# Handling the tokens of the last block in four parts of 16 tiles instead of two halves of 32

**Profiler page.** How to read it: one execution, slowest core, us unless ns; L and a number is a source line. 1 busy time by engine, 2 the same in 40 slices (tenths; PEclk the granted TensorE clock), 3 DMA queues, 4 the chain that set the end, 5 groups by cost and what they waited for, 6 DMA issues and landing times.

```text
span 1988.2 us, 40979 instructions
## 1 busy us (share of the span) xinstructions
PE 1512.4 (76%) x11638; PEld 1331.7 (67%) x11638; DVE 1157.5 (58%) x3602; ACT 899.7 (45%) x2580; POOL 995.5 (50%) x999
## 2 busy tenths in 40 slices
PE   2999995599938897999676549997989756930681
PEld 1777774499837796999544448996889646830681
DVE  5899985478866875555697854334852126630423
ACT  1444443266525442444495524443754325830451
POOL 2999970767435400111000767773247752577663
PEclk9999995599978998999886659997999967975796
DMA  9970005277727512666410127886458544431864
GB/s 215 256 167 2 2 1 133 82 211 218 205 83 225 185 28 68 188 190 191 119 49 1 62 88 229 240 240 222 119 169 239 150 150 121 145 106 54 261 209 148
DMA packets 256314, 286.79 MB, mean 144 GB/s; under 512 B 53343, under 2 KB 192955, under 8 KB 254947
## 3 DMA queue, kind: packets, MB, share of 16 engines
q1 hardware_dynamic: 230419, 224.20, 41.0%
q0 software_dynamic: 25680, 59.97, 8.7%
HBM read 185.50 MB, written 82.82 MB: 135 GB/s over the span
## 4 chain that ended last, share of the span: by engine, by line
PE 20%; POOL 6%; DVE 6%; DMA 6%; issue 5%; SPq 4%; ACT 3%; DVEq 0%; POOLq 0%; ACTq 0%
PE psum L2171 6%; POOL dram_H_rows L1850 4%; PE psum L2194 3%; DMA Z_xt<-dram_H_rows 2%; PE psum L1441 2%; SPq L2295 2%; PE psum L2325 2%; POOL dram_F_result L2256 1%; PE psum L2335 1%; DMA Z_part<-dram_H_result 1%; PE psum L1433 1%; SPq L2437 1%; PE psum L1289 1%; DMA Z_part<-dram_F_result 1%; PE psum L2166 1%
## 5 line engine op out<-in xcount | busy, mean ns | idle before, releaser
L2171 PE MATMUL psum<-Z_xT,Z_wt_F 128*128 128x128 f32 (+1 forms) x1728 | 232.5, 283 | 23.5 <-DVE Z_hT L2241 12.3
L2171 PEld LDWEIGHTS psum<-Z_xT,Z_wt_F 128*128 128x128 f32 (+1 forms) x1728 | 206.6, 184 | 31.0 <-DVE Z_hT L2241 16.2
L2256 POOL DMA_INDIRECT dram_F_result<-Z_y,Z_place x144 | 144.5, 1003 | 131.7 <-ACT Z_y L2224 99.6
L1850 POOL DMA_INDIRECT dram_F_rows<-Z_XM,Z_F_rows x128 | 123.6, 966 | 161.4 <-DVE Z_F_rows L1690 121.0
L2401 POOL DMA_INDIRECT dram_H_result<-Z_y,Z_place x144 | 143.9, 999 | 120.2 <-ACT Z_y L2366 85.0
L2241 DVE TENSOR_TENSOR Z_hT<-Z_h,psum 128x384 f32<-128x384 f32 x144 | 79.7, 553 | 150.3 <-PE psum L2171 122.7
L830 POOL TENSOR_TENSOR all_X<-all_X,all_L_ffn_bo 128x128 f32<-128x128 f32 x64 | 29.1, 455 | 242.7 <-DVE D_lnb L120 242.7
L116 DVE BATCH_NORM_STATS2 all_STATS<-all_X 128x6 f32<-128x128 f32 x512 | 122.6, 284 | 35.9 <-DMA all_X<-in_x 7.7
L1850 POOL DMA_INDIRECT dram_H_rows<-Z_XM,Z_H_rows x128 | 122.7, 959 | 39.0 <-issue 38.1
L2313 PE MATMUL psum<-all_ident,Z_xt 128*128 128x128 f32 x144 | 32.7, 313 | 131.9 <-DMA Z_xt<-dram_H_rows 129.3
L2194 PE MATMUL psum<-Fw_w_down,Z_hT 128*128 (+1 forms) x864 | 121.5, 279 | 6.9 <-ACT Z_y L2224 6.8
(11 more groups left out here) (411 smaller groups left out, 4345.7 us busy)
## 6 DMA issues: line engine op xcount, KB each, us to landing
Z_wt_F<-in_L_ffn_tile SPq DMA_DIRECT2D x144, 341.0 KB
D_wt<-dram_D_weights SPq DMA_DIRECT2D x64, 514.0 KB, 3.5
B_wt<-in_L_ffn_tile SPq DMA_DIRECT2D x80, 258.0 KB
Hw_b_up<-Hw_w_up SPq DMA_DIRECT2D x144, 128.0 KB
dram_F_rows<-all_blank SPq DMA_DIRECT2D x1, 9504.0 KB, 66.7
dram_H_rows<-all_blank SPq DMA_DIRECT2D x1, 9504.0 KB, 82.0
Z_xt<-dram_F_rows SPq DMA_DIRECT2D x72, 132.0 KB
Z_xt<-dram_H_rows SPq DMA_DIRECT2D x72, 132.0 KB
```

The lines of the kernel that those rows point to most:

```text
L1850: pool.indirect_dma_start(self.rows.rearrange("n c -> (n c)").unsqueeze(1), bass.IndirectOffsetOnAxis(ap=self.ROWS[:, t, k:k + 1], axis=0) ...
L2171: last = nc.tensor.matmul(bank[0:nf, c * P:(c + 1) * P], self.wt[t % self.W_SLOTS][:, a, f0:f0 + nf], self.xT[t % 2], start=True, stop=True)
L2256: pool.indirect_dma_start(self.result, bass.IndirectOffsetOnAxis(ap=self.place[v][:, t % 2:t % 2 + 1], axis=0), self.y[u][:, t % 2, :], No ...
```

**Starting point.**

| | us |
|---|---|
| median of 3 runs | 1998.14 |
| the profiled execution | 1990.01 |
| its span | 1988.2 |
| first load of F's expert rows | 1182.4 |
| last send of an H result tile | 1959.3 |
| TensorE busy from 1182 to 1960 | 573.3 of 778 |
| F's matmuls (L2171 x1728, L2194 x864), 144 tiles | 232.5 + 121.5 |
| H's (L2325 x576, L2335 x576, turns L2313), 72 pairs of tiles | 84.8 + 84.1 + 32.7 |

**Task.**

```python
x = x + _L2_gnn_ref(_layernorm(x), adj, ...)     # "E": edge attention inside each graph
x = x + _L2_ffn_ref(_layernorm(x), ...)          # "F": top 2 of 8 experts, gated, hidden 341
x = x + _L3_gnn_ref(_layernorm(x), adj, ...)     # "G": dense graph convolution
x = x + _L3_ffn_ref(x, gamma, beta, ...)         # "H": own norm, top 2 of 8 experts, GELU, hidden 256

# F, per token:
logits = flat @ router_w.T
topk_probs, topk_idx = jax.lax.top_k(softmax(logits), 2)
out = sum over the two experts e of gate_e * ((silu(x @ w1[e].T) * (x @ w3[e].T)) @ w2[e].T)
# G: relu(dis * (A + I) * dis @ (x @ W.T + b));  H: gate_e * (gelu(xn @ W1[e] + b1[e]) @ W2[e] + b2[e])
```

**Change tried.** The ranges of the top-2 layers become four parts of 16 token tiles; layer B (top 1) keeps its two halves. Each part has 2 * 16 + 8 = 40 row tiles. The plan of the last block is written anew with one chain of combination, convolution and route per part, other ranks and other assumed durations. The route's count and the convolution's aggregation share one PSUM bank, whose reader is now tracked by `SharedBank`.

```diff
-HALVES = ((0, 32), (32, 32))
+PARTS = {1: ((0, 32), (32, 32)), 2: ((0, 16), (16, 16), (32, 16), (48, 16))}
-def half_tiles(h, top_k=2):
-    return top_k * HALVES[h][1] + SPARE
+def part_tiles(h, top_k=2):
+    return top_k * PARTS[top_k][h][1] + SPARE
...
+class SharedBank:
+    def __init__(self, bank):
+        self.bank, self.read = bank, None
+    def before_write(self, pe):
+        if self.read is not None:
+            pe.wait_ge(*self.read)
+    def read_at(self, sem, count):
+        self.read = (sem, count)
...
 def plan_dispatch(plan, m, h, rank, every, after=(), route=Route, top_k=2):
-        before = [last_step(f"r{m}{h}", route.STEPS), *after] if t == t0 else [(name, 0, t - 1)]
+        before = [last_step(f"r{m}{h}", route.STEPS), (f"d{m}{h - 1}", 0, t0 - 1), *after] if t == t0 else [(name, 0, t - 1)]
...
+SLOW, SPREAD, BACK, NEXT, WAIT, RATE, LATE, SEND = 1.38, 4.7, -3.0, 68.0, 5.0, 2.33, 22.0, 5.5
 def plan_of_last_layers():
-    every, slower = 6.9, 8.5
-    half_done = every * groups_of(0)[-1] + 24
...
-    gated.run(half_tiles(0), first, middle)
-    plan_dispatch(plan, "F", 1, first, (middle - 6 - first) / half[1], [("dF0", 0, half[0] - 1)])
...
+    edges_due = lambda g: 7.0 * g
+    for h in range(parts):
+        start = edges_due(groups_of(0)[-1]) + 18 if h == 0 else edges_due(NG - 1) + BACK + NEXT * (h - 1)
+        plan_norm(plan, f"nF{h}", h, start, ("eE", 17, groups_of(h)[-1]))
+        plan_logits(plan, "F", h, lambda g: start + 2 + 2.0 * (g - first_group(h)), ...)
+        plan_route(plan, "F", h, start + 8)
+        plan_dispatch(plan, "F", h, start + 20, SEND)
+    first = edges_due(NG - 1) + WAIT
+    end = first + RATE * all_tiles()
...
+    gated.run(all_tiles(), first, end)
+    plan_gated(plan, gated)
+    for h in range(parts):
+        g0, last = first_group(h), h == parts - 1
+        start, slow = first + per_tile * n * (h + 1) + (-10 if last else LATE), 1.0 if last else SLOW
+        plan_combine(plan, "F", h, lambda g: start + slow * 2.5 * (g - g0))
+        plan_norm(plan, f"nG{h}", h, start + slow * 10, (f"cF{h}", 4, groups_of(h)[-1]))
+        plan_convolution(plan, h, lambda g: start + slow * (14 + 4.2 * (g - g0)))
+        plan_norm(plan, f"nH{h}", h, start + slow * 30, (f"gG{h}", 12, groups_of(h)[-1]))
+        plan_logits(plan, "H", h, lambda g: start + slow * (34 + 2.5 * (g - g0)), ...)
+        plan_route(plan, "H", h, start + slow * 44)
+        plan_dispatch(plan, "H", h, start + slow * 56, 2.56 if last else SPREAD)
     start = end + 6
-    gelu.run(half_tiles(0) // 2, start, routed)
-    side(1, start + 8)
+    last = start + w * (all_tiles() // 2 + PARTS[2][-1][1])
+    gelu.run(all_tiles() // 2, start, last)
     plan_gelu(plan, gelu)
+    for h in range(parts):
+        plan_combine(plan, "H", h, lambda g: start + (last - start) * (h + 1) / parts + 10 + 2.5 * (g - first_group(h)))
```

More of the change, by code:

```diff
@@ L1529, in __init__ @@
     def __init__(self, sc, g_in, top_k=2):
-        n = max(n for _, n in HALVES)
-        nt = max(half_tiles(h, top_k) for h in range(len(HALVES)))
+        n = max(n for _, n in PARTS[top_k])
+        nt = max(part_tiles(h, top_k) for h in range(len(PARTS[top_k])))
         self.g_in, self.nt = g_in, nt
@@ L1834, in landed @@
     def landed(self, eng, h):
-        done = sum(n for _, n in HALVES[0:h + 1])
+        done = sum(n for _, n in PARTS[self.K][0:h + 1])
         for u in range(SENDS):
@@ L1865, in of @@
         if self.word_of.get(phase) != j:
-            h = max(h for h in range(len(HALVES)) if first_tile(h, self.K) <= tile)
+            h = max(h for h in range(len(PARTS[self.K])) if first_tile(h, self.K) <= tile)
             self.eng.wait_ge(self.routed, (self.K + 1) * (h + 1))
@@ L1912, in load @@
             self.room_free(sp)
-        for h in range(len(HALVES)):
+        for h in range(len(PARTS[self.m.top_k])):
             if 2 * pair == first_tile(h, self.m.top_k):
@@ L1926, in tails @@
         elif self.earlier is not None and pair == 0:
-            self.earlier.results_in(dve, len(HALVES) - 1)
+            self.earlier.results_in(dve, len(PARTS[self.m.top_k]) - 1)
         if pair >= self.SLOTS:
@@ L2731, in follow, with first_group, groups_of @@
                 run(item)
[L2734 to L2739, removed]
+def first_group(h, top_k=2):
+    return PARTS[top_k][h][0] // GT
+def groups_of(h, top_k=2):
+    return range(first_group(h, top_k), first_group(h, top_k) + PARTS[top_k][h][1] // GT)
 def last_step(name, steps):
@@ L2766, in plan_logits @@
     name, other = f"l{m}{h}", f"l{m}{h - 1}"
-    for g in groups_of(h):
-        back = lambda p, i: (name if g - i >= first_group(h) else other, p, g - i)
+    for g in groups_of(h, EXPERTS[m].top_k):
+        back = lambda p, i: (name if g - i >= first_group(h, EXPERTS[m].top_k) else other, p, g - i)
         r = due(g)
@@ L2814, in plan_gated @@
         early = lambda p, pairs, odd=1: ("xF", p, 2 * (pair - pairs) + odd)
-        half = int(t >= first_tile(1))
+        part = max(h for h in range(len(PARTS[2])) if first_tile(h) <= t)
         if t % 2 == 0:
-            landed = [("dF%d" % h, 1, None) for h in range(len(HALVES)) if t == first_tile(h)]
+            landed = [("dF%d" % h, 1, None) for h in range(len(PARTS[2])) if t == first_tile(h)]
             landed += [("eE", 15, NG - 1)] if t == 0 else []
@@ L2821, in plan_gated @@
         load, tails = ("xF", 0, 2 * pair), ("xF", 12, 2 * pair)
-        plan.add(k(13), "SP", 0.6, [k(5, GatedRun.W_SLOTS), last_step("rF%d" % half, Route.STEPS), ("eE", 15, NG - 1)], seen=3.8, rank=r[13])
+        plan.add(k(13), "SP", 0.6, [k(5, GatedRun.W_SLOTS), last_step("rF%d" % part, Route.STEPS), ("eE", 15, NG - 1)], seen=3.8, rank=r[13])
         plan.add(k(1), "PE", 0.12, [load, k(2, 1)], rank=r[1])
@@ L2845, in plan_gelu @@
         folded = [last_step("fold", FoldedAffine.STEPS)] if p == 0 else []
-        half = max(h for h in range(len(HALVES)) if first_tile(h) <= 2 * p)
-        landed = [("dH%d" % h, 1, None) for h in range(len(HALVES)) if 2 * p == first_tile(h)]
+        part = max(h for h in range(len(PARTS[2])) if first_tile(h) <= 2 * p)
+        landed = [("dH%d" % h, 1, None) for h in range(len(PARTS[2])) if 2 * p == first_tile(h)]
         plan.add(k(0), "SP", 0.45, [k(1, slots), k(10, slots)] + first + landed, seen=2.4, rank=r[0])
-        plan.add(k(11), "SP", 1.2, [k(3, GeluRun.W_SLOTS), last_step(f"rH{half}", Route.STEPS)] + folded, seen=4.0, rank=r[11])
+        plan.add(k(11), "SP", 1.2, [k(3, GeluRun.W_SLOTS), last_step(f"rH{part}", Route.STEPS)] + folded, seen=4.0, rank=r[11])
         plan.add(k(1), "PE", 0.23, [k(0), k(2, 1)] + ([("xF", 10, last)] if p == 0 else []), rank=r[1])
@@ L2867, in plan_combine @@
         r = due(g)
-        u = g - Combine.PARTS
+        u = g - Combine.RING
         free = [(name if u >= first_group(h) else other, 2, u)]
-        earlier = [("cF%d" % (len(HALVES) - 1), 2, NG - 1)] if m == "H" and g == 0 else []
+        earlier = [("cF%d" % (len(PARTS[2]) - 1), 2, NG - 1)] if m == "H" and g == 0 else []
         first = [results, *earlier] if g == first_group(h) else []
@@ L2882, in plan_norm @@
 def plan_norm(plan, name, q, rank, stats):
-    plan.chain(name, "DVE", [1.1, 0.45, 0.65], [stats], rank)
+    plan.chain(name, "DVE", [1.1, 0.45, 0.65], [stats, (f"{name[:2]}{q - 1}", PieceNorm.STEPS - 1, None)], rank)
     plan.add((name + "s", 2, None), "ACT", 1.6, [(name, 2, None)], rank=rank)
@@ L2949, in plan_of_last_layers @@
-    plan_edges(plan, edges_due)
[L2950 to L2958, removed]
@@ L2959, in plan_of_last_layers @@
-    begun = half_done + 5 + 10 + 16
-    sent = begun + 2.56 * half[0]
-    plan_dispatch(plan, "F", 0, begun, 2.56)
+    parts = len(PARTS[2])
+    n, w = part_tiles(0), 2.56
+    edges_due = lambda g: 7.0 * g
+    plan_edges(plan, edges_due)
+    for h in range(parts):
+        start = edges_due(groups_of(0)[-1]) + 18 if h == 0 else edges_due(NG - 1) + BACK + NEXT * (h - 1)
+        plan_norm(plan, f"nF{h}", h, start, ("eE", 17, groups_of(h)[-1]))
+        plan_logits(plan, "F", h, lambda g: start + 2 + 2.0 * (g - first_group(h)),
+                    lambda g: [(f"nF{h}", PieceNorm.STEPS - 1, None)] + ([last_step(f"rF{h - 1}", Route.STEPS)] if h else []))
+        plan_route(plan, "F", h, start + 8)
+        plan_dispatch(plan, "F", h, start + 20, SEND)
@@ L2972, in plan_of_last_layers @@
-    plan_dispatch(plan, "F", 1, first, (middle - 6 - first) / half[1], [("dF0", 0, half[0] - 1)])
+    first = edges_due(NG - 1) + WAIT
+    per_tile = RATE
+    end = first + per_tile * all_tiles()
+    plan.chain("setupG", "DVE", [0.8, 0.5], [("eE", 15, NG - 1)], first)
+    plan.add(("setupGa", 1, None), "ACT", 2.0, [("setupG", 1, None)], rank=first)
+    plan.add(("setupG", 2, None), "DVE", 0.5, [("setupGa", 1, None)], rank=first)
     for q in range(FoldedAffine.PARTS + 1):
```

(76 more changed lines are left out.)

114 lines of the change are left out of this document (55 added, 59 removed).

**Outcome.** The kernel now needs 3.7% less time.

The kernel with four parts takes 1923.01 us (median of 4 runs, 1919.03 to 1929.22) against 1997.33 us for the kernel before on the same chip (4 runs). The ratio is 0.9632, with a 95% interval of 0.9598 to 0.9666: 3.7% faster, some 74 us. The profiled execution took 1926.36 us with a span of 1924.6 us.

What follows compares the result with a forecast made beforehand. The prediction took GpSimd's sends as the bound, TensorE close behind: 1158 us start + 691 us sends + 50 us idle + 28 us tail = 1927 us span, 10 more for the median, about 1935 us, range 1880 to 1980.

Steps and rivals of the forecast that it cites:

- The start of the experts: Start of the last block's experts: the first part's dispatch (41 us) fits inside the edge layer, so near 1158 us, 24 us earlier.
- The sends: GpSimd's indirect DMAs after the experts start: 96 + 160 + 128 + 160 = 544 at 1.27 us each, 691 us.
- The idle time: GpSimd in the last block: 50 us allowed for mismatches with TensorE and for the last chain, against about 170 us before.
- GpSimd becomes the bound: Last block from the experts' start: GpSimd's 691 us of sends set the pace, with TensorE near 630 us close behind.
- The tail: From the last send to the end of the kernel: 28 us.
- The sum: Whole kernel: 1158 + 691 + 50 + 28 = 1927 us of span, plus 10 us for the median, about 1935 us.
- The 10 us that I added: Step from profiled span to median time: 10 us more, taking 1927 us to about 1935 us.
- The way to the other side: Four longer chained sides stall the tiles, GpSimd keeps 170 us idle, 68 added sends make about 2055 us; slower 0.09.

**Why the prediction was right in time, and where its steps missed.**

**The time.** I predicted 1935 us, range 1880 to 1980, and faster with a chance of 0.89; 1923.0 us was measured, with a ratio of 0.963.

**The main cause.** The block used to wait at both of its ends for a half of 64 sends, and now waits for a quarter of 32; in between, the side chains run beside tiles that are ready. At the start, the experts' first load is at 1134.3 us and not at 1182.4 us. At the end, it takes 134 us and not 223 us from F's last result send to H's last dispatch send. From the first load to the last send GpSimd's idle time fell from 172 to 80 us, 41 us of that in F and 51 us in H, which pays for 68 more sends, 86 us. Four kernels with the same plan show that the smaller parts do it and that both ends count. With two halves of 32 tiles the kernel took 1984.4 us, a ratio of 0.994 to the kernel before. With parts of 32, 16 and 16 the ratio was 0.982, with 16, 16 and 32 it was 0.988, and with four of 16 it is 0.963. Each split is worth more with the other made: 0.6% or 1.9% for the first half, 1.3% or 2.5% for the second. These shares hold for this plan, whose numbers were chosen for four parts; a plan adapted to larger parts was not tried, and might take over some of the gain. Against the gain stands the padding: 16 more row tiles per layer than before, about 57 us by estimate, half of the 114 us that 32 more tiles per layer cost when they were added on top.

**The start of the experts, mis-sized.** I put it at 1158 us, 24 us earlier; it moved by 48 us. I read the end of the edge layer as 1155 us from coarse stretches, where its last addition to x had started at 1139.1 us; what followed until 1182 us was VectorE's routing of the second half and GpSimd's sends of the first. After, the first load stands behind the last addition at 1133.9 us. With a first part of 32 tiles under the new plan, the load was back at 1182.4 us, behind 64 sends that began at 1098.6 us.

**The sends, right.** I counted 544 sends after the first load at 1.27 us, 691 us. The trace has 96 + 160 + 128 + 160 of them; the 320 result sends among them follow each other at 1.29 us and not 1.27 us, which makes it some 697 us.

**The idle time, mis-sized, and "GpSimd becomes the bound", not so for F.** I allowed 50 us of idle time; it is 770.9 - 691 = 80 us, after 172 us before. The sum over the whole block, with GpSimd ahead and TensorE close behind it, hid that its two stages differ. In F, from 1134 to 1600 us, TensorE is busy for 432 us and the sends need 415 us; in H, from 1600 to 1906 us, TensorE is busy for 208 us and the sends need 277 us. The larger of each stage, 432 + 277 = 709 us, is nearer to the 772 us than 691 us is, and still leaves 63 us. In F neither engine alone sets the pace. With the third chunk of F's down product left out, 34.6 us less of TensorE's work, the kernel gained 9 us, as little as I would have expected with GpSimd as the bound. With 26 sends of padding left out, 33 us of GpSimd's time, it gained 17 us, and up to H's last dispatch 10 us for 23 us of sends. With 16 more pairs of padding tiles in each layer, F grew by 2.4 us per tile, TensorE's price and not GpSimd's 1.27 us, and GpSimd waited 33 us longer for F's tiles. H grew by 2.3 us per pair, nearer to GpSimd's 2.54 us than to TensorE's 2.8 us, and GpSimd waited no longer.

**The tail, mis-sized.** I kept the 28 us from the last send to the end; it is 19.4 us, since the last combination reads, adds and stores 4 groups and not 8. It was 18.9 us with parts of 32, 16 and 16, and 28.4 and 28.7 us in the two kernels whose last part had 32 tiles under the new plan.

**The sum.** 1158 + 691 + 50 + 28 = 1927 us of span came within 3 us of the measured 1924.6 us because three misses cancelled: -24 us at the start, +30 us of idle time, -9 us of tail. That it came so close is luck; that the time fell, and by about how much, follows from the mechanism. The 10 us that I added to get from the profiled span to the median were those of the kernel before's profiled execution, which lay 8 us below its median; after, the profiled execution lay 3 us above it.

**The way to the other side.** I named 2055 us, if four side chains starved GpSimd as two had done, with 170 us idle. It did not come, as three of the chains run beside tiles that are ready: in the 134 us from 1347 us GpSimd made 102 sends, where it had made 40. It exists all the same: with the last part of 32 tiles, its chain left GpSimd without a single send for 50 us, with the early start in place, and the kernel was 50 us slower than with four parts. How much of that belongs to a plan that was not adapted to the longer chain is open. Doubling the padding made the kernel slower than the one before, 2032.7 us.

**What to carry to other kernels.**

Where a stage hands data to the next in parts, look at both ends of the block: the first part sets when the next stage may start, the last part sets what is exposed behind it, and splitting one end is worth less as long as the other end is large. Price what each part adds, here 8 padded row tiles per part and layer, by the engine that is busiest in each stage; a total over stages with different limits names one engine and misses the sum of the larger ones. Where two engines are within a few per cent of each other, taking work from one of them returns little (here 9 of 34.6 us and 17 of 33 us), while work that is added to both cost 114 us, near the 123 us of the dearer engine.

**What the runs showed of the hardware.**

Indirect DMAs of 128 rows follow each other on GpSimd every 1.26 to 1.29 us. In the chain of waits after, H's dispatch has 1.26 to 1.27 us from start to start with a bar of 0.96 us, and H's result sends have 1.29 us with a bar of 0.98 us.

```profile
1685.28 0.96 POOL dram_H_rows L1865
1686.55 0.96 POOL dram_H_rows L1865
1687.81 0.96 POOL dram_H_rows L1865
1689.07 0.96 POOL dram_H_rows L1865
...
1896.19 0.98 POOL dram_H_result L2416
1897.48 0.98 POOL dram_H_result L2416
1898.77 0.98 POOL dram_H_result L2416
1900.06 0.98 POOL dram_H_result L2416
```

Such a bar is not the transfer: the shortest time from issue to landing of H's dispatch is 2.3 us. The Trainium skill, "Perfetto Trace Analysis", section "DMA Instruction — SWDGE (GPSIMD)", says that the profiler's end of such a DMA is the end of descriptor generation and not of the data movement; by that rule, the trace agrees, as the landing comes after the end of the bar.

With F's third chunk of the down product left out, less went than I expected: of the 45 us that I put on it from the busy time of all three, 34.6 us went, as the mean matmul rose from 278 to 282 ns, and 9 us arrived in the time.

TensorE's granted clock costs time where it is low beside work. With parts of 16, 16 and 32 tiles eight matmuls of H's down product took 1.71 us at 1649.4 us, where the granted clock was 0.50, and 0.89 us at 1656.5 us, where it was 1.00:

```profile
1649.40 1.71 PE psum L2350 x8
...
1656.48 0.89 PE psum L2350 x8
```

In the 50 us in which this kernel's last chain ran without a send the granted clock was 0.67. With two halves under the new plan it was 0.74 in H's stage, and the mean of H's down product was 322 ns; before (0.79) and with four parts (0.86) that mean was 294 ns. So in these two kernels a part of the longer last chain is the lower clock; how much of the total it makes was not measured apart.
